# A linear graph pass with its normalisation step regrouped: square on ScalarE, one factor and offset for edges and nodes, a bf16 bias product

## The chip, the cores and the metric

The kernel runs on one core of a Trainium2 chip. A core has TensorE (PE, with its weight loads as PEld), VectorE (DVE), ScalarE (ACT), GpSimd (POOL) and SyncE (SP), which here only issues DMAs. Each engine works through a queue of its own in order; they meet at semaphores. The metric is the device time of one execution of the whole kernel in microseconds, lower is better.

## What is computed

Four graph layers with 128 features on 100,000 nodes and 50,000 edges sorted by destination, each behind a layer norm and a ReLU. The change is in the third one, and prepares what the fourth reads:

```python
h = jnp.maximum(_layernorm(x, axis=-1), 0.0)
x = x + _L2_gnn_ref(h, edge_index, edge_weight, L2_gnn_W, L2_gnn_b)
h = jnp.maximum(_layernorm(x, axis=-1), 0.0)
x = x + _L3_gnn_ref(edge_index, h)

def _L2_gnn_ref(x, edge_index, edge_weight, W, b):
    row, col = (edge_index[0], edge_index[1])
    msgs = edge_weight[:, None] * x[row]
    agg = jax.ops.segment_sum(msgs, col, num_segments=x.shape[0])
    return agg @ W.T + b
```

The layer norm of a row x with mean m and variance v, behind a ReLU, is max(r x + s, 0) with r = 1/sqrt(v + eps) and s = -m r. The fourth layer also scales each node's row by the inverse root of its degree.

## The kernel before

The program is a row of passes, one after the other with a barrier between them: constants (`load_constants`), a plan, two convolution passes, the filter pass and its node part, then `linear_pass` (about 3331 to 4053 us of the profiled execution) and `last_pass`. The other paths (`edge_pass`, `node_pass`) are not taken for these inputs.

`linear_pass` walks over 196 steps (`STEPS`). One step is 512 nodes (T = 4 tiles of 128 rows) and 256 edges (B = 2 blocks of 128). All engines run the same schedule, made by `Rounds.run`: in round r each engine executes its list of stages in the order of the list, and a stage with lag d works on step r - d. The first and last rounds are written out; those between are a hardware loop of 8 rounds a turn. With A = L = 8, NODE is 8. Buffers have 2, 4 or 8 slots, and a semaphore per stage counts the steps done.

What happens to an edge block: GpSimd gathers the source rows (`gather`, L1798) into `stage`; VectorE takes `bn_stats` of each block (`measure`, lag 0, L1828), the difference of the half means (`subtract_halves`, lag 1, L1837) and its square (`square_gap`, lag 1, L1841); GpSimd adds the half sums (`add_halves`, L1809 and L1810); VectorE adds square and inner sums (`variance`, lag 2, L1848); ScalarE takes the root (`root`, lag 3, L1896); VectorE inverts (`invert`, lag 4, L1854, six columns: two edge blocks and four node tiles) and makes the edges' offset (`edge_shift`, lag 4, L1858); ScalarE normalises (`relu`, lag 5, L1903); TensorE transposes (`turn`, lag 6, L1938); ScalarE copies (`evacuate`, lag 7, L1910); TensorE multiplies by W (`weigh`, lag 8, L1946); ScalarE writes the weighted product into a ring in SBUF (`into_ring`, lag 9, L1915).

What happens to a node step: VectorE builds the 0/1 matrix that picks edges (`choose`, lag 15, L1295, called by `write_select`); TensorE writes the bias into a PSUM bank and adds eight products of that matrix with ring rows (`sums`, lag 16, L1954 and L1959); VectorE adds the old row (`finish`, lag 17, L1879); ScalarE copies the row's four extra columns, the inverse root of the degree among them (`inverse_root`, lag 17, L1923). The new row's statistics are taken in `measure` of the round after (lag 18, L1832, four tiles), together with the edges of that round, and go through the same stages. Then VectorE makes the two extra columns that the last pass reads, `factor` (lag 22, L1863: rstd times the inverse root) and `offset` (lag 22, L1867). SyncE stores the rows (`store`, lag 23) once `s_aux` says that both columns are there.

The bias product multiplies the fp32 identity with the fp32 bias, repeated over four tiles. In the filter pass biases are added another way: `load_constants` splits a bias into three bf16 parts, one on each of three partitions (`k.bias3`), and a product of a 3 x 128 tile of ones with it adds them up.

The order of VectorE's stages in a round is that of this list:

```python
rounds.run(dve, ((4, invert, NORMS), (1, subtract_halves, NORMS), (2, variance, NORMS), (NODE + L + 6, factor, STEPS),
                 (4, edge_shift, NORMS), (NODE + L - 1, choose, STEPS), (1, square_gap, NORMS), (NODE + L + 6, offset, STEPS),
                 (0, measure, NORMS), (NODE + L + 1, finish, STEPS)))
```

## Time and profile before

| what | value |
| --- | --- |
| time, median of 3 runs | 4638.57 us (4632.77 to 4647.48) |
| profiled execution: its time | 4638.36 us |
| profiled execution: its span in the trace | 4636.6 us |
| busy over the span | PE 89%, DVE 80%, ACT 67%, POOL 69% |
| TensorE's granted clock, mean | 0.948 of full |
| DVE select, L1295, all passes | 784 times, 1218 ns |
| PE bias product, L1954 | 392 instructions (2 for each of 196 steps), 219.3 us busy |

The profile's page gives busy time for each engine over the whole span and for 40 equal slices. Slices 29 to 35 are `linear_pass`. The timeline lists instructions by start; a line may stand for several of one kind (x2, x16), then its time is that of all of them. Instructions of one engine overlap in it by their pipelines, so the spacing of the starts is what an instruction costs its engine, and is shorter than its duration. A bracket at the end is the idle time before it and what ended it.

### The profile page before, as it was taken

The numbers are of one execution on the slowest core, as the hardware profiler recorded it, in microseconds if no ns is written. First come the engines' busy times: TensorE is split into PE (matmuls) and PEld (weight loads), VectorE is DVE, ScalarE is ACT, GpSimd is POOL, SyncE is SP. The second block draws the span as 40 slices with busy tenths as digits, with TensorE's granted clock in tenths as the row PEclk, the third lists the DMA queues.
The fourth block names the chain that finished last, engine by engine and source line by source line (L and its number), as shares of the span: only waits on it lengthen the run. The fifth ranks groups of instructions, "written<-read, shape, count | busy, mean of one in ns | idle before, by whom it ended". The sixth has DMA issues, their size and how long they took to land. (4 is left out here: it accounts for less than half of the span.)

```text
span 4636.6 us, 127807 instructions
## 1 busy us (share of the span) xinstructions
PE 4136.8 (89%) x29470; PEld 3517.8 (76%) x29471; DVE 3694.5 (80%) x12784; ACT 3111.1 (67%) x8656; POOL 3190.3 (69%) x3407
## 2 busy tenths in 40 slices
PE   2799999899999969888888868999699999969998
PEld 1799999899999967666666645666478888758886
DVE  5799999556666648777777758999789999958887
ACT  0799999644334427676666748999665555468886
POOL 1777777377777747888888864444588888477774
PEclk7799999899999978999999989999899999989999
DMA  1677777589999955666656659999868888779997
GB/s 43 188 245 243 247 244 244 176 246 271 268 263 271 265 154 96 92 94 92 92 92 92 93 72 259 295 299 298 217 153 197 194 197 194 186 191 249 251 249 188
DMA packets 1528947, 904.40 MB, mean 195 GB/s; under 512 B 142412, under 2 KB 1472367, under 8 KB 1528791
## 3 DMA queue, kind: packets, MB, share of 16 engines
q1 hardware_dynamic: 1409623, 745.99, 58.0%
q0 software_dynamic: 119168, 156.70, 19.7%
q8 instruction: 53, 0.87, 0.1%
q14 instruction: 103, 0.84, 0.1%
HBM read 550.85 MB, written 351.47 MB: 195 GB/s over the span
## 5 line engine op out<-in xcount | busy, mean ns | idle before, releaser
L1295 DVE TENSOR_TENSOR select<-lane,place 128x1024 f32<-128x1024 f32 x784 | 955.0, 1218 | 20.2 <-PEq L118 14.7
L635 POOL DMA_INDIRECT sums<-summed,sidx x392 | 643.7, 1642 | 126.9 <-issue 116.6
L1368 POOL DMA_INDIRECT stage<-x,src_col x392 | 442.5, 1129 | 281.1 <-ACT h L1468 140.9
L1798 POOL DMA_INDIRECT stage<-table,src_col x392 | 495.9, 1265 | 102.0 <-issue 84.0
L1638 POOL DMA_INDIRECT stage<-table,src_col x392 | 393.2, 1003 | 152.8 <-issue 147.9
L2006 POOL DMA_INDIRECT stage<-table,src_col x392 | 407.1, 1039 | 130.7 <-issue 128.0
L1736 PE MATMUL ps_c<-ring,select 128*128 x3136 | 479.9, 276 | 0.0
L1527 PE MATMUL ps_c<-ring,select 128*128 x3136 | 479.6, 276 | 0.0
L944 POOL TENSOR_TENSOR x<-x,bias 128x512 f32<-128x512 f32 x196 | 252.7, 1289 | 300.5 <-POOLq L58 300.5
L1959 PEld LDWEIGHTS ps_c<-ring,select 128*128 128x128 f32 x3136 | 381.9, 192 | 95.2 <-issue 95.2
L2070 PEld LDWEIGHTS ps_c<-ring,select 128*128 128x128 f32 x3136 | 382.4, 192 | 94.3 <-issue 94.3
L1736 PEld LDWEIGHTS ps_c<-ring,select 128*128 128x128 f32 x3136 | 414.9, 193 | 0.0
L1527 PEld LDWEIGHTS ps_c<-ring,select 128*128 128x128 f32 x3136 | 414.7, 193 | 0.0
L1692 ACT ACTIVATE ring<-ps_sum,share_col 128x128 f32 (+1 forms) x392 | 122.5, 364 | 432.9 <-PE ps_sum L1722 427.9
L1959 PE MATMUL ps_c<-ring,select 128*128 x3136 | 382.8, 275 | 0.4 <-DVE select L1295 0.4
L2070 PE MATMUL ps_c<-ring,select 128*128 x3136 | 383.0, 275 | 0.0
L1667 DVE TENSOR_TENSOR y<-ps_c,res 128x512 f32<-128x512 f32 x196 | 135.5, 691 | 307.6 <-PE ps_c L1736 305.7
L763 ACT ACTIVATE h<-rows,shift,rstd 128x128 f32<-128x128 f32 x392 | 171.8, 485 | 255.4 <-DVE shift L666 255.4
L2048 ACT ACTIVATE h<-node_x 128x128 f32<-128x128 f32 x784 | 319.9, 479 | 2.7 <-PE ps_c L2070 2.7
L1468 ACT ACTIVATE h<-node_x,shift,rstd 128x128 f32<-128x128 f32 x784 | 320.6, 482 | 0.0
L1734 PE MATMUL ps_c<-wt,h_t 128*128 128x128 f32 x1568 | 307.9, 278 | 6.7 <-ACT ring L1692 3.3
L2026 DVE SCALAR_TENSOR_TENSOR y<-ps_c,node_x 128x128 f32<-128x128 f32 x784 | 220.7, 344 | 115.3 <-PE ps_c L2070 104.2
(253 smaller groups left out, 11747.1 us busy)
## 6 DMA issues: line engine op xcount, KB each, us to landing
table<-y SPq DMA_DIRECT2D x390, 264.0 KB, 4.5
node_x<-table SPq DMA_DIRECT2D x390, 264.0 KB, 3.7
table<-y SPq DMA_DIRECT2D x390, 256.0 KB, 3.2
sums<-zeros SPq DMA_DIRECT2D x195, 264.0 KB
agg<-sums SPq DMA_DIRECT2D x195, 264.0 KB
node_x<-x SPq DMA_DIRECT2D x195, 256.0 KB, 2.9
node_x<-table SPq DMA_DIRECT2D x195, 256.0 KB
res<-x SPq DMA_DIRECT2D x195, 256.0 KB
```

The costliest lines, as they stand in the source:

```text
L635: pool.indirect_dma_start(out=sums, out_offset=bass.IndirectOffsetOnAxis(ap=sidx[:, s, q:q + 1], axis=0), in_=summed[:, s, q, :], in_offse ...
L1295: return v.tensor_tensor(select[:, slot, :, :], k.lane[:, :].unsqueeze(1).to_broadcast([P, T * B, P]), k.place[:, bass.ds(i * T * B, T * B ...
L1368: pool.indirect_dma_start(out=stage[:, s, q, :], out_offset=None, in_=table, in_offset=bass.IndirectOffsetOnAxis(ap=k.src_col[:, e * B + q ...
L1468: made = sc.activation(h[:, s % 2, j, :], x[:, (s - A) % 8, j, :], ACT.Relu, bias=shift[:, s, B + j:B + j + 1], scale=rstd[:, s, B + j:B + ...
L1527: last = t.matmul(where[:, j, :], select[:, s % 4, j * B + q, :], ring[:, bass.ds(places[j * B + q], D)], start=False, stop=(q == B - 1))
L1638: pool.indirect_dma_start(out=stage[:, s, q, :], out_offset=None, in_=table, in_offset=bass.IndirectOffsetOnAxis(ap=k.src_col[:, e * B + q ...
L1736: last = t.matmul(where[:, j, :], select[:, s % 4, j * B + q, :], ring[:, bass.ds(places[j * B + q], D)], start=False, stop=(q == B - 1))
L1798: pool.indirect_dma_start(out=stage[:, s, q, :], out_offset=None, in_=table, in_offset=bass.IndirectOffsetOnAxis(ap=k.src_col[:, e * B + q ...
L1959: last = t.matmul(where[:, j, :], select[:, s % 4, j * B + q, :], ring[:, bass.ds(places[j * B + q], D)], start=False, stop=(q == B - 1 an ...
L2006: pool.indirect_dma_start(out=stage[:, s, q, :], out_offset=None, in_=table, in_offset=bass.IndirectOffsetOnAxis(ap=k.src_col[:, e * B + q ...
L2048: made = sc.activation(h[:, s % 4, j, :], x[:, s, j, 0:D], ACT.Relu, bias=x[:, s, j, AUX + 2:AUX + 3], scale=x[:, s, j, AUX + 1:AUX + 2])
L2070: last = t.matmul(where[:, j, :], select[:, s % 4, j * B + q, :], ring[:, bass.ds(places[j * B + q], D)], start=False, stop=(q == B - 1 an ...
```

## The change

VectorE no longer squares the gap: ScalarE does, with one activation over six columns, at the end of its round behind `root`. `factor` and `edge_shift` are replaced by one `scale` over six columns: rstd times a tile `ones_inv`, whose two edge columns are 1 and whose four node columns are the inverse roots, copied there by ScalarE. One `offset` over six columns replaces the two offset computations (edges and nodes); it stands at lag 4 behind `measure`. ScalarE then copies the node columns of both into the row to be stored (`into_rows`, lag 22), and gives `s_aux`. So VectorE issues five small instructions a round in place of seven, and ScalarE four more: `square_gap`, one more copy in `inverse_root`, and two in `into_rows`. `relu` takes scale and bias from the new tiles and waits for the new `offset`. The bias product takes three bf16 rows and `ones3` in place of the fp32 identity; `load_constants` splits five biases in place of four.

VectorE, one round of the loop in `linear_pass`, before: the small operations stand ahead of and behind `select` (the matrix of `choose`); `gap`, `square`, `var`, `std` and `rstd` are the steps of the norm, `eshift` the edges' offset.

```order
L1854 RECIPROCAL rstd<-std 128x6
L1836 REGISTER_ALU
L1837 TENSOR_TENSOR gap<-stats 128x6
L1848 TENSOR_TENSOR var<-square,inner 128x6
L1863 TENSOR_TENSOR y<-rstd,y 128x4
L1858 SCALAR_TENSOR_TENSOR eshift<-both,rstd 128x2
L1295 ISA
L1295 TENSOR_TENSOR select<-lane,place 128x1024
L1841 SCALAR_TENSOR_TENSOR square<-gap 128x6
L1867 SCALAR_TENSOR_TENSOR y<-both,y 128x4
L1828 BN_STATS stats<-stage 128x6 x2
```

The same engine and place in the changed kernel:

```order
L1854 RECIPROCAL rstd<-std 128x6
L1838 REGISTER_ALU
L1841 TENSOR_TENSOR gap<-stats 128x6
L1848 TENSOR_TENSOR var<-square,inner 128x6
L1295 ISA
L1295 TENSOR_TENSOR select<-lane,place 128x1024
L1863 REGISTER_ALU
L1864 TENSOR_TENSOR factor<-rstd,ones_inv 128x6
L1830 BN_STATS stats<-stage 128x6 x2
L1834 BN_STATS stats<-y 128x6 x4
L1868 SCALAR_TENSOR_TENSOR shift<-both,factor 128x6
L1880 TENSOR_TENSOR y<-ps_c,node_x 128x4x128
```

Between `var` and `select` nothing is computed any more, one product stands behind `select`, and the offset has moved behind the statistics, right ahead of the row sum.

ScalarE, the end of one round of the loop and the start of the next, before:

```order
L1903 ACTIVATE plain<-stage,eshift,rstd 128x128 x2
L1896 ACTIVATE std<-var,eps 128x6
L1923 ACTIVATE y<-node_x 128x4x4
L1915 ISA
```

The same in the changed kernel:

```order
L1915 ACTIVATE plain<-stage,shift,factor 128x128 x2
L1897 ACTIVATE std<-var,eps 128x6
L1900 REGISTER_ALU
L1903 ACTIVATE square<-gap 128x6
L1937 ACTIVATE ones_inv<-node_x 128x4
L1938 ACTIVATE y<-node_x 128x4x4
L1907 ACTIVATE y<-factor 128x4
L1908 ACTIVATE y<-shift 128x4
L1927 ISA
```

Four small activations have come in ahead of the wait with which the next round begins; no load of an activation table stands among them.

```diff
--- before.py
+++ after.py
@@ -138,14 +138,14 @@
     k.f1, k.f1_t = k.sb("f1", [P, R]), k.sb("f1_t", [R, P])
     k.f1_bias = k.sb("f1_bias", [P, 1])
     k.o1_bias = k.sb("o1_bias", [P, 1])
-    k.ones3, k.bias3 = k.sb("ones3", [3, P], BF16), k.sb("bias3", [3, 4, D], BF16)
+    k.ones3, k.bias3 = k.sb("ones3", [3, P], BF16), k.sb("bias3", [3, 5, D], BF16)
     k.conv_bias, parts = k.sb("conv_bias", [P, 1]), k.own("conv_bias_parts", [P, 2])
     k.raw = k.own("raw", [P, len(mats), P])
-    part, rest3 = k.own("part", [3, 3, 4, D], BF16), k.own("rest3", [3, 2, 4, D])
+    part, rest3 = k.own("part", [3, 3, 5, D], BF16), k.own("rest3", [3, 2, 5, D])
     s_third = k.sem("s_third")
     s_const, s_load, s_pe, s_sum = k.sem("s_const"), k.sem("s_load"), k.sem("s_pe"), k.sem("s_sum")
     psw = k.ps_a
-    k.B3 = {m: k.bias3[:, n, :] for n, m in enumerate(rows[4:8])}
+    k.B3 = {m: k.bias3[:, n, :] for n, m in enumerate(rows[4:9])}
     k.W = {m: k.wt[:, n, :] for n, m in enumerate(mats)}
     k.B = {m: k.bias[:, n, :] for n, m in enumerate(rows)}
     k.B["L0_0"], k.B["L0_1"] = k.bias[:, len(rows), :], k.bias[:, len(rows) + 1, :]
@@ -204,7 +204,7 @@
                                         ALU.add).then_inc(s_sum, 1)
             dve.wait_ge(s_sum, n_mats + 4)
 
-            whole, v, link = k.bias[0:3, 4:8, :], nc.vector, Chain(dve, s_third, None)
+            whole, v, link = k.bias[0:3, 4:9, :], nc.vector, Chain(dve, s_third, None)
             dve.wait_ge(s_const, 6)
             link(v.memset(k.ones3[:, :], 1.0))
             link(v.tensor_copy(part[:, 0, :, :], whole))
@@ -1757,7 +1757,7 @@
     stats = sb("stats", [P, 4, rows, 6])
     gap, square, inner, var = (sb(n, [P, 2, rows]) for n in ("gap", "square", "inner", "var"))
     both, rstd = sb("both", [P, 8, rows]), sb("rstd", [P, 4, rows])
-    std, eshift = sb("std", [P, 2, rows]), sb("eshift", [P, 2, B])
+    std, ones_inv, factor, shift = sb("std", [P, 2, rows]), sb("ones_inv", [P, 8, rows]), sb("factor", [P, 4, rows]), sb("shift", [P, 4, rows])
     s_got = [k.lasting_sem(f"{name}_got{s}") for s in range(8)]
     s_x = [k.sem(f"{name}_x{s}") for s in range(4)]
     s_stored = [k.sem(f"{name}_stored{s}") for s in range(8)]
@@ -1765,8 +1765,11 @@
      s_inv, s_factor, s_aux) = (k.sem(f"{name}_{n}") for n in (
          "preset", "stats", "gap", "square", "both", "var", "std", "rstd", "shift", "relu", "edge_turned", "plain_t", "edge_product", "edges", "select",
          "product", "y", "inv", "factor", "aux"))
-    bias = k.B["L2_gnn_b"]
-    EDGE, NODE = 0, A
+    bias = k.B3["L2_gnn_b"]
+    EDGE, NODE, BEHIND = 0, A, A + L + 2
+
+    def has_nodes(n):
+        return not isinstance(n, int) or 0 <= n - BEHIND < STEPS
 
     with nc.Block() as block:
         @block.sync
@@ -1805,7 +1808,6 @@
                     pool.wait_ge(s_var, n - 1)
                 if known(n, 8):
                     pool.wait_ge(s_shift, n - 7)
-                    pool.wait_ge(s_aux, min(max(n - 7 - (A + L + 2), 0), STEPS))
                 p.tensor_tensor(inner[:, s % 2, :], stats[:, s % 4, :, 2], stats[:, s % 4, :, 5], ALU.add)
                 p.tensor_tensor(both[:, s, :], stats[:, s % 4, :, 1], stats[:, s % 4, :, 4], ALU.add).then_inc(s_both, 1)
 
@@ -1834,11 +1836,9 @@
 
             def subtract_halves(n, s):
                 dve.wait_ge(s_stats, n + 1)
+                if known(n, 2):
+                    dve.wait_ge(s_square, n - 1)
                 v.tensor_tensor(gap[:, s % 2, :], stats[:, s % 4, :, 1], stats[:, s % 4, :, 4], ALU.subtract).then_inc(s_gap, 1)
-
-            def square_gap(n, s):
-                dve.wait_ge(s_gap, n + 1)
-                v.scalar_tensor_tensor(square[:, s % 2, :], gap[:, s % 2, :], D / 4, gap[:, s % 2, :], ALU.mult, ALU.mult).then_inc(s_square, 1)
 
             def variance(n, s):
                 dve.wait_ge(s_both, n + 1)
@@ -1850,21 +1850,22 @@
             def invert(n, s):
                 dve.wait_ge(s_std, n + 1)
                 if known(n, 4):
+                    dve.wait_ge(s_factor, n - 3)
+                v.reciprocal(rstd[:, s % 4, :], std[:, s % 2, :]).then_inc(s_rstd, 1)
+
+            def scale(n, s):
+                dve.wait_ge(s_rstd, n + 1)
+                if has_nodes(n):
+                    dve.wait_ge(s_inv, n - BEHIND + 1)
+                if known(n, 4):
                     dve.wait_ge(s_relu, n - 3 if not isinstance(n, int) else min(n - 3, STEPS))
-                v.reciprocal(rstd[:, s % 4, :], std[:, s % 2, :]).then_inc(s_rstd, 1)
-
-            def edge_shift(n, s):
-                dve.wait_ge(s_rstd, n + 1)
-                v.scalar_tensor_tensor(eshift[:, s % 2, :], both[:, s, 0:B], -0.5, rstd[:, s % 4, 0:B], ALU.mult, ALU.mult).then_inc(s_shift, 1)
-
-            def factor(i, s):
-                dve.wait_ge(s_rstd, i + A + L + 3)
-                dve.wait_ge(s_inv, i + 1)
-                v.tensor_tensor(y[:, s, :, AUX + 1], rstd[:, (s + A + L + 2) % 4, B:rows], y[:, s, :, AUX], ALU.mult).then_inc(s_factor, 1)
-
-            def offset(i, s):
-                dve.wait_ge(s_factor, i + 1)
-                v.scalar_tensor_tensor(y[:, s, :, AUX + 2], both[:, (s + A + L + 2) % 8, B:rows], -0.5, y[:, s, :, AUX + 1], ALU.mult, ALU.mult).then_inc(s_aux, 1)
+                if known(n - BEHIND, 4):
+                    dve.wait_ge(s_aux, n - BEHIND - 3)
+                v.tensor_tensor(factor[:, s % 4, :], rstd[:, s % 4, :], ones_inv[:, s, :], ALU.mult).then_inc(s_factor, 1)
+
+            def offset(n, s):
+                dve.wait_ge(s_factor, n + 1)
+                v.scalar_tensor_tensor(shift[:, s % 4, :], both[:, s, :], -0.5, factor[:, s % 4, :], ALU.mult, ALU.mult).then_inc(s_shift, 1)
 
             def choose(i, s):
                 if known(i, 4):
@@ -1878,11 +1879,11 @@
                     dve.wait_ge(s_stored[s], uses(i - 8, s, 8, 1))
                 v.tensor_tensor(y[:, s, :, 0:D], bank(k.ps_c, s), x[:, s % 4, :, 0:D], ALU.add).then_inc(s_y, 1)
 
+            v.memset(ones_inv[:, :, :], 1.0).then_inc(s_preset, 1)
             v.memset(stats[:, :, :, :], 0.0).then_inc(s_preset, 1)
-            dve.wait_ge(s_preset, 1)
-            rounds.run(dve, ((4, invert, NORMS), (1, subtract_halves, NORMS), (2, variance, NORMS), (NODE + L + 6, factor, STEPS),
-                             (4, edge_shift, NORMS), (NODE + L - 1, choose, STEPS), (1, square_gap, NORMS), (NODE + L + 6, offset, STEPS),
-                             (0, measure, NORMS), (NODE + L + 1, finish, STEPS)))
+            dve.wait_ge(s_preset, 2)
+            rounds.run(dve, ((4, invert, NORMS), (1, subtract_halves, NORMS), (2, variance, NORMS), (NODE + L - 1, choose, STEPS),
+                             (4, scale, NORMS), (0, measure, NORMS), (4, offset, NORMS), (NODE + L + 1, finish, STEPS)))
 
         @block.scalar
         @k.only("sorted")
@@ -1895,12 +1896,23 @@
                     act.wait_ge(s_rstd, n - 1)
                 sc.activation(std[:, s % 2, :], var[:, s % 2, :], ACT.Sqrt, bias=k.eps[:, 0:1], scale=1.0 / D).then_inc(s_std, 1)
 
+            def square_gap(n, s):
+                act.wait_ge(s_gap, n + 1)
+                if known(n, 2):
+                    act.wait_ge(s_var, n - 1)
+                sc.activation(square[:, s % 2, :], gap[:, s % 2, :], ACT.Square, scale=D ** 0.5 / 2).then_inc(s_square, 1)
+
+            def into_rows(i, s):
+                act.wait_ge(s_shift, i + BEHIND + 1)
+                sc.activation(y[:, s, :, AUX + 1], factor[:, (s + BEHIND) % 4, B:rows], ACT.Copy)
+                sc.activation(y[:, s, :, AUX + 2], shift[:, (s + BEHIND) % 4, B:rows], ACT.Copy).then_inc(s_aux, 1)
+
             def relu(e, s):
                 act.wait_ge(s_shift, e + 1)
                 if known(e, 2):
                     act.wait_ge(s_eturned, e - 1)
                 for q in range(B):
-                    made = sc.activation(plain[:, s % 2, q, :], stage[:, s, q, 0:D], ACT.Relu, bias=eshift[:, s % 2, q:q + 1], scale=rstd[:, s % 4, q:q + 1])
+                    made = sc.activation(plain[:, s % 2, q, :], stage[:, s, q, 0:D], ACT.Relu, bias=shift[:, s % 4, q:q + 1], scale=factor[:, s % 4, q:q + 1])
                 made.then_inc(s_relu, 1)
 
             def evacuate(e, s):
@@ -1920,10 +1932,13 @@
                 act.wait_ge(s_x[s % 4], uses_last(i, s, 4))
                 if known(i, 8):
                     act.wait_ge(s_stored[s], uses(i - 8, s, 8, 1))
+                act.wait_ge(s_factor, i + BEHIND - 7)
+                act.wait_ge(s_preset, 2)
+                sc.activation(ones_inv[:, (s + BEHIND) % 8, B:rows], x[:, s % 4, :, AUX], ACT.Copy)
                 sc.activation(y[:, s, :, AUX:W], x[:, s % 4, :, AUX:W], ACT.Copy).then_inc(s_inv, 1)
 
             rounds.run(act, ((EDGE + 9, into_ring, STEPS), (EDGE + 7, evacuate, STEPS), (EDGE + 5, relu, STEPS),
-                             (3, root, NORMS), (NODE + L + 1, inverse_root, STEPS)))
+                             (3, root, NORMS), (1, square_gap, NORMS), (NODE + L + 1, inverse_root, STEPS), (NODE + L + 6, into_rows, STEPS)))
 
         @block.tensor
         @k.only("sorted")
@@ -1951,7 +1966,7 @@
                 places = ring_places(nc, k, i)
                 if known(i, 2):
                     pe.wait_ge(s_y, i - 1)
-                t.matmul(where, k.ident[:, :], bias.unsqueeze(1).to_broadcast([P, T, D]), start=True, stop=False, skip_group_check=True)
+                t.matmul(where, k.ones3[:, :], bias.unsqueeze(1).to_broadcast([3, T, D]), start=True, stop=False, skip_group_check=True)
                 pe.wait_ge(s_select, i + 1)
                 pe.wait_ge(s_edges, i + LEAD if not isinstance(i, int) else min(i + LEAD, STEPS))
                 for j in range(T):
```

## Rows read from the trace of the kernel before

**Rows 1.** Busy time by engine, 3400 to 4050 us (us, PE, PEld, DVE, ACT, POOL, PEclk, DMA, GB/s).

```profile
3400.00:4050.00 650.00, 647.41 (x4504) 536.59 (x4502) 649.00 (x2832) 363.92 (x1282) 517.38 (x728) 1.00 0.84 194
```

**Rows 2.** Waits, 3400 to 4050 us (waiting <- releaser: total us, times, longest).

```profile
ACT ring L1915 <- PE ps_sum L1946: 250.3, 178, 2.1
...
ACT y L1923 <- DMA table<-y: 24.5, 30, 3.1
...
PEld ps_c L1954 <- DVE y L1879: 11.6, 44, 0.3
```

**Rows 3.** Timeline, VectorE, one round of the loop (start us, us, what).

```profile
3702.88 0.67 DVE L1879 TENSOR_TENSOR y<-ps_c,node_x 128x512 f32<-128x512 f32 x1
3703.47 0.18 DVE L1854 RECIPROCAL rstd<-std 128x6 f32<-128x6 f32 x1
3703.57 0.13 DVE L1837 TENSOR_TENSOR gap<-stats 128x6 f32<-128x6 f32 x1
3703.61 0.16 DVE L1848 TENSOR_TENSOR var<-square,inner 128x6 f32<-128x6 f32 x1
3703.69 0.17 DVE L1863 TENSOR_TENSOR y<-rstd,y 128x4 f32<-128x4 f32 x1
3703.77 0.15 DVE L1858 SCALAR_TENSOR_TENSOR eshift<-both,rstd 128x2 f32<-128x2 f32 x1
3703.84 1.22 DVE L1295 TENSOR_TENSOR select<-lane,place 128x1024 f32<-128x1024 f32 x1
3704.97 0.16 DVE L1841 SCALAR_TENSOR_TENSOR square<-gap 128x6 f32<-128x6 f32 x1
3705.05 0.16 DVE L1867 SCALAR_TENSOR_TENSOR y<-both,y 128x4 f32<-128x4 f32 x1
3705.12 0.48 DVE L1828 BATCH_NORM_STATS2 stats<-stage 128x6 f32<-128x128 f32 x2
...
3706.29 0.67 DVE L1879 TENSOR_TENSOR y<-ps_c,node_x 128x512 f32<-128x512 f32 x1
```

**Rows 4.** Timeline, VectorE, an early round without L1863 and L1867.

```profile
3395.77 0.67 DVE L1879 TENSOR_TENSOR y<-ps_c,node_x 128x512 f32<-128x512 f32 x1
...
3396.51 0.16 DVE L1848 TENSOR_TENSOR var<-square,inner 128x6 f32<-128x6 f32 x1
3396.58 0.16 DVE L1858 SCALAR_TENSOR_TENSOR eshift<-both,rstd 128x2 f32<-128x2 f32 x1
...
3399.03 0.67 DVE L1879 TENSOR_TENSOR y<-ps_c,node_x 128x512 f32<-128x512 f32 x1
```

**Rows 5.** Timeline, TensorE, two rounds after the last gather.

```profile
4004.03 1.02 PE L1954 MATMUL ps_c<-bias,ident 128*128 128x512 f32 x2
...
4004.89 1.95 PE L1959 MATMUL ps_c<-ring,select 128*128 x16
...
4007.34 1.02 PE L1954 MATMUL ps_c<-bias,ident 128*128 128x512 f32 x2
```

**Rows 6.** Groups by line, TensorE: a bias product in bf16, filter pass.

```profile
L831 PE MATMUL ps_c<-bias,ones 3*128 3x256 bf16 x196 | 55.8, 285 | 0.0
```

**Rows 7.** Timeline, ScalarE, the same round of the loop.

```profile
3703.82 0.62 ACT L1915 ACTIVATE ring<-ps_sum,weight_col 128x128 f32 x2 [1.34 <-PE ps_sum L1946]
...
3705.37 0.30 ACT L1896 ACTIVATE std<-var,eps 128x6 f32<-128x6 f32 x1
3705.71 0.22 ACT L1923 ACTIVATE y<-node_x 128x16 f32<-128x16 f32 x1
```

**Rows 8.** Timeline, GpSimd: second gather of an early round, then of a loop round.

```profile
3397.25 1.45 POOL L1798 DMA_INDIRECT stage<-table,src_col  x1 [0.30 <-issue]
...
3700.88 1.60 POOL L1798 DMA_INDIRECT stage<-table,src_col  x1 [0.30 <-issue]
```

**Rows 9.** Timeline, VectorE, at the start: the last step of the bias split.

```profile
26.66 0.74 DVE L217 SCALAR_TENSOR_TENSOR bias<-part,ident,rest 3x512 bf16<-3x512 bf16 x1
```

**Rows 10.** Busy time in the filter pass, columns as in rows 1.

```profile
1960.00:2060.00 100.00, 87.12 (x491) 66.24 (x492) 78.13 (x424) 69.44 (x211) 82.34 (x59) 0.90 0.61 93
```

## The prediction, made before the changed kernel was run

> **What bounds the kernel now.** The page's 40 slices show where `linear_pass` stands and that nearly all its engines are busy, so a share of busy time decides nothing. Three views do. The busy time by stretch [rows 1] gives VectorE 649.0 of 650 us and TensorE 647.4, GpSimd 517 and ScalarE 364: two candidates, VectorE and TensorE, and much room on ScalarE. The waits [rows 2] show who is early. ScalarE waits 250 us for TensorE's edge product, so it runs ahead. TensorE waits for VectorE's `y` 44 times, 11.6 us in all, ahead of its bias product, and VectorE does not wait for TensorE at all. The timeline says how much there is between them. One round of VectorE [rows 3] goes from `finish` at 3702.88 to `finish` at 3706.29, 3.41 us, without a gap. TensorE's own round shows where it runs free, behind the last gather, where VectorE has less to do and leaves it behind: bias product at 4004.03 and at 4007.34 [rows 5], 3.31 us. So VectorE's round is the limit, and TensorE is 0.10 us behind it: an edit of VectorE's list alone could win at most that 0.10 us.
>
> GpSimd fills a round too, but by waiting within an instruction: the second gather takes 1.60 us in a round of 3.41 us and 1.45 us in one of 3.26 us [rows 8]. It starts inside `select` and shrinks with VectorE's round, so it follows and does not lead.
>
> **VectorE: two small operations fewer.** In [rows 3] the starts of the small operations are 0.10, 0.04, 0.08, 0.08 and 0.07 us apart (reciprocal to gap, to var, to L1863, to L1858, to `select`), and behind `select` 0.08 and 0.07 (square, L1867, statistics). A small operation costs its spacing, 0.07 to 0.08 us, and not its 0.15 us. The changed round has five of them in place of seven. It is not wider work that counts: six columns or two, the spacing is the same. So a round costs 3.41 - 0.15 = 3.26 us. The trace of before has that round: the early ones, in which L1863 and L1867 do not run yet, hold five small operations, both statistics, `select` and `finish`, and go from 3395.77 to 3399.03, 3.26 us [rows 4], with gathers beside them. The two that are dropped act in 196 rounds, of which the last five are chains between engines and not full rounds: 191 x 0.15 = 28.7 us gained. Bounds: 0.04 us a piece (gap to var) gives 191 x 2 x 0.04 = 15.3 us, 0.10 us (reciprocal to gap) 38.2 us. I take 0.075, the spacing of the very operations that go and of the whole round in [rows 4].
>
> The new product waits for four things (rstd, the node columns, `relu`, the stored columns), all three or more rounds old save rstd, which was made ahead of `select`, 1.1 us before. The new offset waits for the product across the statistics, 1.2 us. Queued behind both is only VectorE's own round. The moved offset comes at 2.6 us into the round (counted from the reciprocal) where L1858 was at 0.3 us. Its readers are `relu` and `into_rows` on ScalarE, below.
>
> **The square on ScalarE.** `variance` now waits for ScalarE: gap in VectorE's round r, square on ScalarE, sum in round r + 1. ScalarE's order puts the square behind ring, copy, `relu` and root. It begins a round when the last offset is there and copied, about at the start of VectorE's next round, and reaches the square 1.55 + 0.3 us later [rows 7]. VectorE asks for it 3.26 us after the gap. Slack 1.3 us, so nothing is waited for. ScalarE loses its lead of about a round. TensorE's `turn` and `weigh` read what ScalarE made in the round before, with more than 1 us to spare, and the gather waits for the `relu` of eight steps back.
>
> **ScalarE: four activations more.** From the ring's first start at 3703.82 to root at 3705.37 is 1.55 us, to `inverse_root` 1.89, and that lasts 0.22 [rows 7]: 2.11 us a round. Six spacings now stand between root and the next ring where two stood. The nearest rows for one are the length of the small copy, 0.22, and the space from root to copy, 0.34 us. Then the round is 1.55 + 6 x 0.22 = 2.87 or 1.55 + 6 x 0.34 = 3.59 us. I take 0.22, since the new ones are small copies like L1923 and three of the four have no wait that can come late. 2.87 lies under 3.26 and costs nothing; the other end is a rival.
>
> The Trainium skill speaks against this part. "ScalarE: Activation LUTs", Rules for kernel authors, budgets some 0.3 us for each activation beside the elements. With it ScalarE's round would be about 1.55 + 6 x 0.3 = 3.35 us, over VectorE's 3.26. The row of 0.22 us speaks against the rule, the spacing of 0.34 us for it; no row here shows five small ones in a line.
>
> **The bias product.** Before, it holds TensorE from 4004.03 to 4004.89 [rows 5], 0.86 us. After, it is one bf16 instruction of 512 columns. The trace has one of 256 columns at 285 ns [rows 6]; the new one costs between that and twice that. TensorE's round is 3.31 - 0.86 + 0.285 to 0.57 = 2.74 to 3.02 us. Under 3.26 in either case, so by itself this part gives nothing; what it does is take away the 3.31 that would have stopped VectorE's gain at 0.10 us a round. TensorE then waits 0.2 to 0.5 us a round for `y`.
>
> **What it costs.** `load_constants` works on 5 x 128 in place of 4 x 128 columns in eight operations; the last takes 0.74 us [rows 9], a quarter more of eight such is at most 1.5 us, and the casts are shorter: 1.1 us, on the path. At the pass's end the last norm's square crosses to ScalarE and back and two copies stand ahead of the last store: three small activations at 0.22 to 0.34, 0.7 to 1.0 us; I take 0.9. The stores are released by ScalarE and somewhat later in a round; SyncE's loads behind them have rounds to spare. The copy L1923 waited 30 times for an older store, 24.5 us [rows 2]; ScalarE coming later in the round makes that rarer.
>
> **Sum.** -28.7 + 1.1 + 0.9 = -26.7 us against the profiled execution's 4638.4 us, which is the median of the runs to 0.2 us: 4612 us, 0.6% less. The parts' ends give 4638.4 - 38.2 + 1.8 = 4602 and 4638.4 - 15.3 + 2.5 = 4625.6 us.
>
> **Rivals.** (1) *ScalarE becomes the bound.* Every engine waits for ScalarE once its round is over 3.26 us, at a spacing of 0.285 us; over 0.31 us it is slower than before. At 0.34 us: 3.59 - 3.41 = 0.18 x 191 = 34 us more, 4675 us. For it: the space of 0.34 us in [rows 7], and that the new chain ends in a wait for VectorE's offset. Against it: the copy's 0.22 us, and that the 0.34 us stood ahead of an operation that waits for DMAs. (2) *The same by the rule of 0.3 us*, as a mechanism: six spacings between 0.285 and 0.31 us, a round of about 3.35 us, gain 0.06 x 191 = 11 us, 4629 us. The page named above gives it. (3) *TensorE's clock falls.* It was granted in full in [rows 1] with TensorE busy all the time; in the filter pass, 87% busy, it was 0.90 of full [rows 10]. After the change TensorE is 84 to 93% busy. At 3.02 / 0.90 = 3.36 us it would set the round again and leave 0.05 x 191 = 10 us, 4630 us; at 2.74 / 0.90 = 3.04 us it costs nothing. The Trainium skill, "TensorE: Matmul & The Clock Gate", Part 1, says that idle time throttles the array to the lower of two levels, and would make this likelier than the rows do. (4) *The gain does not come*, as GpSimd's round is fixed at 3.41 us and not stretched: then 4640 us. [rows 4, 8] speak against it.
>
> **Chances.** Forecast 77% (4602 to 4626), rival 1 7%, rival 2 6%, rival 3 6%, rival 4 4%. The forecast's time is given. The range must leave out 2 in 10 at most; it takes in rivals 2 and 3: 4600 to 4630. A difference under 0.3% (14 us) cannot be told from none. Faster: the forecast less its upper edge, 0.75. Slower: rival 1, 0.07. The rest, 0.18, is within.
>
> **What would show it.** On VectorE, `finish` to `finish` in the loop 3.26 us, five small operations 0.07 to 0.10 us apart, still no idle time. On TensorE, one bias instruction a step of some 0.4 us and idle time ahead of it, released by `y`. On ScalarE, no wait at the ring but one at `into_rows`, released by the offset, 0.3 us or more; if there is none, and VectorE waits for square or std, rival 1 or 2 holds. On GpSimd, a second gather of about 1.45 us. The granted clock in the stretch says whether rival 3 acts. The prediction is wrong if a small operation's spacing grows when a wait for another engine stands at it, for then two operations fewer do not give two spacings.

## The result, and the profile after

| | before | changed |
|---|---|---|
| median of 6 runs, us | 4636.23 (4632.68 to 4647.48) | 4610.42 (4599.42 to 4615.61) |
| profiled execution, us | 4638.36 | 4599.42 |
| its span, us | 4636.6 | 4597.7 |

The ratio of the times is 0.994, with an interval of 0.9927 to 0.9953: 0.6% less, about 26 us. The forecast was 4612 us, 26.7 us less. The profiled execution happened to be the lowest of the six runs, so its 38.9 us must not be read as the gain. Three pieces make it up (the 0.4 us that the barrier between the passes took longer are left out):

- 12 us lie ahead of the linear pass. Its first gather starts at 3332.2 us before and at 3320.2 after, and nothing of the change stands there but a bias split that is 0.8 us longer. In the profiles of all kernels below, the first reciprocal of the pass starts anywhere from 3332 to 3362 us, whatever the kernel. That is scatter between executions.
- 23 us lie in the linear pass, from its first gather to its last reciprocal: 720.8 us before, 697.8 after.
- 4 us lie in `last_pass`, from its first gather to the end of the span: 4636.6 - 4063.0 = 573.6 us before and 4597.7 - 4028.4 = 569.3 us after. Its gathers, before and after:

```profile
L2006 POOL DMA_INDIRECT stage<-table,src_col x392: 947/952/1993, 4063.0 to 4588.3; - x196
...
L2021 POOL DMA_INDIRECT stage<-table,src_col x392: 947/952/1951, 4028.4 to 4551.4; - x196
```

The code of `last_pass` is the same in both kernels. Even so this piece is not plain scatter: it takes 573.7 to 576.5 us in the four profiles of kernels with all seven operations (before, e3, e4, e11 below), 564.2 to 571.5 us in the nine with the regrouped step, and 569.3 us both times that the changed kernel was profiled. What shortens it is open.

Because of the scatter ahead of the pass, the experiments are read in two measures: the time, and the **pass**, the stretch on VectorE from the first reciprocal to the last `finish`. Its ends come from the groups of these two lines. The columns are the number of instructions, their shortest, median and longest in ns, and the first and last start. Before:

```profile
L1854 DVE RECIPROCAL rstd<-std x214: 165/178/191, 3345.8 to 4053.0; 128x6 f32<-128x6 f32 x107
...
L1879 DVE TENSOR_TENSOR y<-ps_c,node_x x196: 665/672/678, 3385.7 to 4049.0; 128x512 f32<-128x512 f32 x196
```

After:

```profile
L1854 DVE RECIPROCAL rstd<-std x214: 172/176/192, 3333.7 to 4018.0; 128x6 f32<-128x6 f32 x107
...
L1880 DVE TENSOR_TENSOR y<-ps_c,node_x x196: 675/679/693, 3375.8 to 4014.3; 128x512 f32<-128x512 f32 x196
```

The pass takes 4049.0 - 3345.8 = 703.2 us before and 4014.3 - 3333.7 = 680.6 us after: 22.6 us less. From first to last `finish` it is 663.3 and 638.6 us.

**The loop.** One round of the changed loop, timeline of VectorE and ScalarE (it answers [rows 3, 7]):

```profile
3689.39 0.68 DVE L1880 TENSOR_TENSOR y<-ps_c,node_x 128x512 f32<-128x512 f32 x1
3689.99 0.18 DVE L1854 RECIPROCAL rstd<-std 128x6 f32<-128x6 f32 x1
3690.09 0.12 DVE L1841 TENSOR_TENSOR gap<-stats 128x6 f32<-128x6 f32 x1
...
3690.13 0.15 DVE L1848 TENSOR_TENSOR var<-square,inner 128x6 f32<-128x6 f32 x1
3690.20 1.22 DVE L1295 TENSOR_TENSOR select<-lane,place 128x1024 f32<-128x1024 f32 x1
3690.80 1.48 POOL L1801 DMA_INDIRECT stage<-table,src_col  x1 [0.30 <-issue]
3691.34 0.17 DVE L1864 TENSOR_TENSOR factor<-rstd,ones_inv 128x6 f32<-128x6 f32 x1
3691.37 0.30 ACT L1897 ACTIVATE std<-var,eps 128x6 f32<-128x6 f32 x1
...
3691.56 0.20 ACT L1903 ACTIVATE square<-gap 128x6 f32<-128x6 f32 x1
3691.66 0.20 ACT L1937 ACTIVATE ones_inv<-node_x 128x4 f32<-128x4 f32 x1
3691.75 0.21 ACT L1938 ACTIVATE y<-node_x 128x16 f32<-128x16 f32 x1
...
3692.60 0.14 DVE L1868 SCALAR_TENSOR_TENSOR shift<-both,factor 128x6 f32<-128x6 f32 x1
3692.66 0.68 DVE L1880 TENSOR_TENSOR y<-ps_c,node_x 128x512 f32<-128x512 f32 x1
3692.77 0.21 ACT L1907 ACTIVATE y<-factor 128x4 f32<-128x4 f32 x1 [0.81 <-DVE shift L1868]
3692.88 0.19 ACT L1908 ACTIVATE y<-shift 128x4 f32<-128x4 f32 x1
```

`finish` to `finish` is 3.27 us where [rows 3] has 3.41. VectorE has five small operations, no gap, and the second gather is back at 1.48 us. On ScalarE the small activations start 0.10 us apart, and only then does it wait for the offset.

The waits from 3400 to 4020 us (it answers [rows 2]):

```profile
ACT y L1907 <- DVE shift L1868: 168.7, 191, 1.7
...
PEld ps_c L1969 <- DVE y L1880: 93.6, 182, 1.2
...
DVE var L1848 <- POOL both L1812: 3.9, 9, 0.4
```

The waits at the ring and at the older store are gone. ScalarE and TensorE both wait for VectorE in nearly every round, and VectorE waits only nine times, for `both`. Those nine are rounds of a state that turns out to matter. TensorE in the same stretch, by window and by group (they answer [rows 1, 5]):

```profile
3400.00:4020.00 620.00, 562.99 (x4266) 477.18 (x4266) 614.34 (x2446) 440.23 (x2045) 486.72 (x725) 1.00 0.87 203
...
L1969 PE MATMUL ps_c<-bias,ones 3*128 3x512 bf16 x188 | 72.3, 384 | 51.6 <-DVE y L1880 51.3 <-issue 0.2
```

TensorE is 91% busy at a granted clock of 1.00, the upper of its two levels (2.4 GHz), and the bias product takes 384 ns.

**What the sum did not have.** Among the 195 rounds, `finish` to `finish`, the single round of [rows 3] is not the mean. Before, 134 rounds take 3.40 to 3.42 us, but 40 take 3.56 to 3.64, two in each turn of eight of the hardware loop: the loop's mean is 3.457 us. After, 161 rounds take 3.27 or 3.28 us and the loop has no long ones, but the first fifteen do: 4.62, thirteen of 3.81, 3.99 us. Timeline of the changed kernel, GpSimd and VectorE, in one of those:

```profile
3411.89 0.20 POOL L1812 TENSOR_TENSOR both<-stats 128x6 f32<-128x6 f32 x1
...
3412.13 0.17 DVE L1848 TENSOR_TENSOR var<-square,inner 128x6 f32<-128x6 f32 x1 [0.43 <-POOL both L1812]
...
3412.21 1.22 DVE L1295 TENSOR_TENSOR select<-lane,place 128x1024 f32<-128x1024 f32 x1
...
3412.25 2.01 POOL L1801 DMA_INDIRECT stage<-table,src_col  x1 [0.16 <-issue]
```

`select` starts 0.04 us ahead of the first gather, and the gather takes 2.01 us. This is so 17 times in a row, three times ahead of the first `finish` and in fourteen of the fifteen long rounds; in the fifteenth it ends. In the kernel before, L1858 stood between `var` and `select`. The same place there:

```profile
3378.43 0.17 DVE L1848 TENSOR_TENSOR var<-square,inner 128x6 f32<-128x6 f32 x1 [1.84 <-POOL both L1810]
...
3378.51 0.15 DVE L1858 SCALAR_TENSOR_TENSOR eshift<-both,rstd 128x2 f32<-128x2 f32 x1
...
3378.55 0.97 POOL L1798 DMA_INDIRECT stage<-table,src_col  x1 [0.16 <-issue]
3378.58 1.23 DVE L1295 TENSOR_TENSOR select<-lane,place 128x1024 f32<-128x1024 f32 x1
```

Here the gather starts 0.03 us ahead of `select` and takes 0.97 us. The Trainium skill, "SBUF — State Buffer", in its section on the two separate sides, says that VectorE and GpSimd share a port pair that is granted to one of them for a whole instruction, so that the other stands until it ends. The rows agree in one direction: the gather that starts behind `select` takes 1.04 us more than the one ahead of it, a little less than the 1.18 us of `select` that were left. They do not show the other direction: with the gather ahead, `select` takes 1.23 us, no longer than its usual 1.22. No `select` of the pass takes over 1.23 us, before or after.

The state holds itself. `both` comes after the second gather, `var` starts 0.04 us after `both` has ended and `select` 0.08 us after that, while the next first gather starts 0.16 us after `both` has ended. Both starts hang on the same event, so `select` wins by 0.04 us again, and VectorE idles 0.43 us a round. It ends at the first turn of the hardware loop, in the changed kernel:

```profile
3431.19 0.17 DVE L1848 TENSOR_TENSOR var<-square,inner 128x6 f32<-128x6 f32 x1 [0.43 <-POOL both L1812]
...
3431.31 0.97 POOL L1801 DMA_INDIRECT stage<-table,src_col  x1 [0.16 <-issue]
...
3431.43 1.23 DVE L1295 TENSOR_TENSOR select<-lane,place 128x1024 f32<-128x1024 f32 x1
```

```profile
L1295 DVEq FUSED_REGOPS  x160: 80/80/93, 3431.3 to 3951.6; - x160
```

### The profile page after: what moved, and what is told of

It reads as the page before. It is cut to its first block and busy times, and to the rows that moved or that the text cites. A ratio compares the mean times of both kernels' runs of the same rounds, so it can differ in the third digit from the quotient of the medians.

```text
span 4597.7 us, 128506 instructions
## 1 busy us (share of the span) xinstructions
PE 4061.1 (88%) x29274; PEld 3468.3 (75%) x29275; DVE 3657.5 (80%) x12393; ACT 3192.4 (69%) x9458; POOL 3174.0 (69%) x3407
## 5 line engine op out<-in xcount | busy, mean ns | idle before, releaser
L1801 POOL DMA_INDIRECT stage<-table,src_col x392 | 476.1, 1215 | 100.4 <-issue 100.3
L1638 POOL DMA_INDIRECT stage<-table,src_col x392 | 393.5, 1004 | 152.8 <-issue 147.3
L2021 POOL DMA_INDIRECT stage<-table,src_col x392 | 404.7, 1032 | 131.1 <-issue 129.0
L1527 PE MATMUL ps_c<-ring,select 128*128 x3136 | 479.4, 275 | 0.0
L1736 PE MATMUL ps_c<-ring,select 128*128 x3136 | 478.3, 275 | 0.0
L2085 PEld LDWEIGHTS ps_c<-ring,select 128*128 128x128 f32 x3136 | 382.2, 192 | 94.3 <-issue 94.3
L1527 PEld LDWEIGHTS ps_c<-ring,select 128*128 128x128 f32 x3136 | 414.4, 192 | 0.0
L1736 PEld LDWEIGHTS ps_c<-ring,select 128*128 128x128 f32 x3136 | 413.2, 192 | 0.0
L1974 PE MATMUL ps_c<-ring,select 128*128 x3136 | 404.5, 282 | 0.9 <-DVE select L1295 0.9
L1974 PEld LDWEIGHTS ps_c<-ring,select 128*128 128x128 f32 x3136 | 367.1, 192 | 45.6 <-issue 45.6
L2085 PE MATMUL ps_c<-ring,select 128*128 x3136 | 382.8, 275 | 0.0
```

The source lines that it names most:

```text
L1527: last = t.matmul(where[:, j, :], select[:, s % 4, j * B + q, :], ring[:, bass.ds(places[j * B + q], D)], start=False, stop=(q == B - 1))
L1638: pool.indirect_dma_start(out=stage[:, s, q, :], out_offset=None, in_=table, in_offset=bass.IndirectOffsetOnAxis(ap=k.src_col[:, e * B + q ...
L1736: last = t.matmul(where[:, j, :], select[:, s % 4, j * B + q, :], ring[:, bass.ds(places[j * B + q], D)], start=False, stop=(q == B - 1))
L1801: pool.indirect_dma_start(out=stage[:, s, q, :], out_offset=None, in_=table, in_offset=bass.IndirectOffsetOnAxis(ap=k.src_col[:, e * B + q ...
L1974: last = t.matmul(where[:, j, :], select[:, s % 4, j * B + q, :], ring[:, bass.ds(places[j * B + q], D)], start=False, stop=(q == B - 1 an ...
L2021: pool.indirect_dma_start(out=stage[:, s, q, :], out_offset=None, in_=table, in_offset=bass.IndirectOffsetOnAxis(ap=k.src_col[:, e * B + q ...
```

## The experiments

The theory after the result (A): the changed kernel's round is right, and it loses about 10 us in the first rounds, since `select` now starts ahead of the gather. The rivals: the long rounds are a matter of filling the pipeline (B), and it is the bias product, not the two operations, that brought the gain (C).

**e1: the factor ahead of `select`.** One small operation is put back between `var` and `select`.

```diff
-(2, variance, NORMS), (NODE + L - 1, choose, STEPS), (4, scale, NORMS), (0, measure, NORMS)
+(2, variance, NORMS), (4, scale, NORMS), (NODE + L - 1, choose, STEPS), (0, measure, NORMS)
```

> The changed kernel with one stage moved on VectorE: the product factor = rstd x ones_inv stands ahead of select again, as L1863 and L1858 did before, so that 0.15 us and not 0.08 us lie between var and select. Theory A (a race of 0.04 us): in the changed kernel's first 17 rounds with a select, select starts 0.04 us before GpSimd's first gather and the gather then takes 2.01 us in place of 0.97; with the factor between, the gather starts first, takes 0.97 us, and no round of 3.81 us is left; time 8 to 11 us below the changed kernel's, about 4601 us, its loop still at 3.27 us. Rival B (the 3.81 us rounds come from ScalarE or TensorE filling up late, as the square and the copies now wait for VectorE): the rounds of 3.81 us stay and the time is the changed kernel's, 4610 us.

Measured: 4625.04 us, ratio 0.9975 [0.9961, 0.9989], pass 697.4 us. The rounds of 3.81 us are gone, so the mechanism of A holds and B falls. The total of A was wrong: the loop's rounds went from 3.27 up to 3.33 to 3.69 us. A round of e1, VectorE:

```profile
3600.74 0.15 DVE L1848 TENSOR_TENSOR var<-square,inner 128x6 f32<-128x6 f32 x1
3600.81 0.16 DVE L1864 TENSOR_TENSOR factor<-rstd,ones_inv 128x6 f32<-128x6 f32 x1
3600.95 1.23 DVE L1295 TENSOR_TENSOR select<-lane,place 128x1024 f32<-128x1024 f32 x1
```

Between factor and `select` are 0.14 us where 0.08 stand in the rounds that are written out ahead of the loop. Those rounds stayed at 3.27 us, so the loss belongs to the loop. The queue's steps between `var` and `select` account for it. All 160 rounds of the loop have the register step of `choose`. In 80 of them it is the only one, as here, and they take 3.33 to 3.35 us. In 40 a register step for the factor's waits is added (3.45 to 3.47 us). In 20 there are two of these and a semaphore step (3.62 or 3.63 us), and in the last 20 one register step more (3.68 or 3.69 us). In the changed kernel the factor's steps lie behind the long `select`, and the loop's rounds stay at 3.27 and 3.28 us.

**e2: the changed kernel with the fp32 bias product.**

```diff
-t.matmul(where, k.ones3[:, :], bias.unsqueeze(1).to_broadcast([3, T, D]), start=True, stop=False, skip_group_check=True)
+t.matmul(where, k.ident[:, :], bias.unsqueeze(1).to_broadcast([P, T, D]), start=True, stop=False, skip_group_check=True)
```

> The changed kernel with the bias product in fp32 by the identity as before (one part undone). Theory: TensorE's own round is 3.31 us and takes over from VectorE's 3.27, so the loop goes at 3.31 us, VectorE waits for TensorE's product once its lead of one round is used up (3.3 us / 0.04 us a round, some 80 rounds), and the time is 3 to 7 us above the changed kernel's, 4613 to 4618 us. Rival (the bf16 product is where the gain comes from): the time goes back to before's, 4636 us.

Measured: 4611.83 us, ratio 0.9943 [0.9927, 0.9959], pass 687.3 us, 6.7 more than with the bf16 product. The rounds stay at 3.275 us in the mean for 79 rounds behind the long ones. Then, as expected after some 80, the turns of eight take over TensorE's pace: 3.310 us a round, in each turn to the end of the loop. Of the 6.7 us, 2.7 lie in the loop and 4.0 in the last twenty rounds. The time does not show them: the ratio is the changed kernel's 0.994.

**e3: the kernel before with the bf16 bias product alone.** `bias3` gets its fifth row, and `linear_pass` takes `k.B3` with `ones3`, as in the change.

> The kernel before with the bf16 bias product alone. Theory: VectorE's round stays 3.41 us, TensorE idles some 0.6 us ahead of each bias product, and the time is that of before plus about 1 us for the longer split at the start: 4637 us, not to be told from 4636. Rival (TensorE was the bound): up to 10 us or more below.

Measured: 4639.76 us, ratio 1.0004 [0.9994, 1.0015], pass 703.5 us against 703.2. The product alone brings nothing, and e2 has 15.9 of the 22.6 us in the pass without it, at the same ratio of the times. C falls. What the product does in the changed kernel is small: it lets the later rounds go at 3.275 in place of 3.31 us.

**e4: the kernel before with `select` right behind `var`.** L1863 and L1858 move behind it; all seven operations stay.

```diff
-(2, variance, NORMS), (NODE + L + 6, factor, STEPS), (4, edge_shift, NORMS), (NODE + L - 1, choose, STEPS), (1, square_gap, NORMS)
+(2, variance, NORMS), (NODE + L - 1, choose, STEPS), (NODE + L + 6, factor, STEPS), (4, edge_shift, NORMS), (1, square_gap, NORMS)
```

> The kernel before with the same seven small operations on VectorE, only that L1863 and L1858 stand behind select and not ahead of it, so 0.08 us lie between var and select. Theory A (the race): the first rounds with a select go at 3.81 us or more as in the changed kernel, with a first gather of 2.0 us, and the time is 6 to 11 us above before's, 4642 to 4647 us, though nothing is added. Rival B (the slow rounds need the square on ScalarE): no round of 3.8 us, 4636 us.

Measured: 4639.01 us, ratio 1.0008 [0.9997, 1.0019], pass 708.0 us, 4.8 more. The time does not show the loss of 6 to 11 us that theory A expected; the pass shows why it is smaller. The long start costs 9.4 us and the loop gives 4.9 us back. The long start appears in the old kernel too: 4.58, twelve rounds of 3.80 to 3.82, 3.96 and 4.05 us. Its timeline has the same order as the changed kernel:

```profile
3391.78 0.17 DVE L1848 TENSOR_TENSOR var<-square,inner 128x6 f32<-128x6 f32 x1 [0.47 <-POOL both L1810]
3391.86 1.22 DVE L1295 TENSOR_TENSOR select<-lane,place 128x1024 f32<-128x1024 f32 x1
3391.91 2.01 POOL L1798 DMA_INDIRECT stage<-table,src_col  x1 [0.16 <-issue]
```

And the loop loses its rounds of 3.56 to 3.64 us; its rounds stand at 3.42 to 3.44. So both effects come from what stands in the row of short operations ahead of `select`. A long round of the kernel before shows it, VectorE:

```profile
3461.53 0.16 DVE L1848 TENSOR_TENSOR var<-square,inner 128x6 f32<-128x6 f32 x1
3461.70 0.17 DVE L1863 TENSOR_TENSOR y<-rstd,y 128x4 f32<-128x4 f32 x1
3461.78 0.15 DVE L1858 SCALAR_TENSOR_TENSOR eshift<-both,rstd 128x2 f32<-128x2 f32 x1
3461.97 1.22 DVE L1295 TENSOR_TENSOR select<-lane,place 128x1024 f32<-128x1024 f32 x1
```

`var` to L1863 is 0.17 us where [rows 3] has 0.08, and L1858 to `select` 0.19 where it has 0.07: 0.21 us more in this round. The register steps are the cause here too. Where L1863's wait is one of them (ALU_OP) and not a plain semaphore step, the round is long, in all 40 cases and in no other round of the loop:

```profile
L1862 DVEq EVENT_SEMAPHORE  x156: 21/21/21, 3399.3 to 4053.0; - x156
L1862 DVEq ALU_OP  x40: 40/40/40, 3433.9 to 3966.5; - x40
...
L1295 DVEq FUSED_REGOPS  x160: 80/80/93, 3434.2 to 3983.7; - x160
```

**e5: the changed kernel with the square back on VectorE**, behind `select`.

```diff
-(NODE + L - 1, choose, STEPS), (4, scale, NORMS)
+(NODE + L - 1, choose, STEPS), (1, square_gap, NORMS), (4, scale, NORMS)
```

> The changed kernel with the square back on VectorE, behind select, so six small operations in place of five. Theory (an operation costs its spacing of 0.075 us): the loop's round goes from 3.275 to 3.35 us, the time from 4610 to about 4624 us. The rounds of 3.8 us at the start stay, as select still follows var. Rival (the gain came from the order alone, that is from semaphore and register steps now hidden behind select): the loop stays at 3.28 to 3.30 us, 4611 to 4614 us.

Measured: 4638.87 us against 4652.48 for the kernel before on the same chip, ratio 0.9971 [0.9958, 0.9983]; pass 694.8 us, 14.2 more; loop round 3.35 us, 0.075 more, which is one spacing.

**e6: eight more small activations a round** on ScalarE, into a tile that nobody reads.

```diff
+for extra in range(8):
+    sc.activation(idle[:, s, extra, :], x[:, s % 4, :, AUX], ACT.Copy)
```

> The changed kernel with eight more small copies (128x4) on ScalarE in each node step, into a tile that nobody reads. In the changed kernel's trace ScalarE's small activations start 0.10 us apart and ScalarE waits 1.0 us a round for VectorE's offset. Theory: eight of them take 0.8 us of that wait, the loop stays at 3.275 us and the time at 4610 us. Rival (the 0.22 us of my prediction, the length of one): 1.8 us a round, ScalarE's round becomes about 4.0 us and sets the pace, 4750 us. With the 0.3 us of the Trainium skill (ScalarE: Activation LUTs, Rules for kernel authors) it would be 4.7 us a round and about 4880 us.

Measured: 4621.14 us against 4652.48 for the kernel before on the same chip, ratio 0.9946 [0.9928, 0.9964]; pass 680.7 us, loop rounds unchanged at 3.27 and 3.28 us. ScalarE's list in the changed kernel and here (timeline of e6, and its window):

```profile
3689.96 0.89 ACT L1940 ACTIVATE idle<-node_x 128x4 f32<-128x4 f32 x8
...
3450.00:3950.00 500.00, 462.89 (x3517) 392.68 (x3516) 500.00 (x1986) 480.72 (x2904) 426.50 (x612) 1.00 0.89 206
```

Eight starts take 0.8 us (3689.96 to the next copy at 3690.75): 0.10 us each. ScalarE is busy 481 of 500 us, the wait for the offset has gone from the list, and VectorE has not noticed.

**e9: gap between `var` and `select`.** This puts back what keeps the gather ahead, by an operation with one wait in place of the factor.

```diff
-(1, subtract_halves, NORMS), (2, variance, NORMS), (NODE + L - 1, choose, STEPS)
+(2, variance, NORMS), (1, subtract_halves, NORMS), (NODE + L - 1, choose, STEPS)
```

> The changed kernel with VectorE's subtraction (gap) moved from ahead of var to behind it, so that it stands between var and select; nothing is added. Theory: var to select becomes 0.12 us or more, GpSimd's first gather starts ahead of select, the rounds of 3.81 us are gone; gap waits for little, so the loop stays at 3.28 us (the factor at this place cost up to 0.4 us a round in some rounds, by the four things that it waits for). Time 4600 to 4603 us. Rival: whatever stands between var and select exposes its semaphore steps; then the loop's mean grows by 0.05 us or more, as with the factor there, and the time is 4610 us or above.

Measured: 4607.47 us, again against 4652.48, ratio 0.991 [0.9893, 0.9927]; pass 669.3 us, 11.3 less than the changed kernel; no long start, loop rounds 3.26 to 3.29 us. The theory holds.

**e10: the gap on GpSimd, half sums ahead of the gathers.** VectorE has four small operations left, in the order `var`, reciprocal, `select`. Cut from the edit:

```diff
+p.tensor_tensor(gap[:, s % 2, :], stats[:, s % 4, :, 1], stats[:, s % 4, :, 4], ALU.subtract)   # in add_halves, GpSimd
-rounds.run_straight(((-2, gather, STEPS), (1, add_halves, NORMS)))
+rounds.run_straight(((1, add_halves, NORMS), (-2, gather, STEPS)))
```

> The changed kernel with the subtraction moved to GpSimd, whose half sums now stand ahead of the gathers, and VectorE's order var, reciprocal, select. VectorE issues four small operations a round. Theory (VectorE is the bound, GpSimd only follows): the loop goes at 3.20 us, the reciprocal keeps var and select apart so that no round of 3.81 us is left, and the time is about 4588 us. Rival (GpSimd has no room): its own round is 2.78 us without blocking and 2.94 us with the subtraction; if its small operations are blocked by select too, it sets the pace at over 3.28 us and the time is 4610 us or more.

Measured: 4608.09 us against 4652.48, ratio 0.9904 [0.9884, 0.9924]; pass 670.5 us. Most rounds take 3.19 to 3.22 us as expected, but 34 take 3.3 to 5.0 us, so the whole is no better than e9. GpSimd and, from the waits, VectorE:

```profile
3602.26 0.50 POOL L1813 TENSOR_TENSOR gap<-stats 128x6 f32<-128x6 f32 x1
3602.72 0.20 POOL L1814 TENSOR_TENSOR inner<-stats 128x6 f32<-128x6 f32 x1
...
DVE stats L1833 <- DMA stage<-table,src_col: 3.9, 8, 1.1
```

The gap starts inside a `select`, ends 0.07 us behind it and takes 0.50 us, where its neighbour takes 0.20. From 3450 to 3950 us a gather lands too late for the statistics eight times. What sets off the irregular rounds is open.

**e11: the kernel before, only reordered.** All seven operations, in the order reciprocal, `var`, gap, `select`, L1863, L1858, square, L1867.

> The kernel before, all its seven small operations, in another order on VectorE: reciprocal, var, gap, select, L1863, L1858, square, L1867. In the trace of before two rounds in eight take 3.56 and 3.63 us and not 3.41, since the register and semaphore steps of L1863 and of select come among short operations. Theory: with those of L1863 and L1858 behind select they are hidden, and gap between var and select keeps the gather ahead of select; rounds of 3.42 us throughout, about 0.04 us less than before's mean of the loop, 6 to 9 us below before's time, with nothing taken out. Rival (only the number of operations counts): before's time.

Measured: 4649.52 us against 4648.90, ratio 0.9998 [0.9984, 1.0013]; pass 698.2 us, 5.0 less, and no round over 3.46 us but the first (3.54). The pass is shorter in the one profile, but the time does not show it, and the 6 to 9 us expected did not come. In this profile `last_pass` takes 576.5 us, 2.8 more than before; whether that goes with the kernel or is scatter is open.

**e12 and e13: the changed kernel and e9 again**, on the chip of e11.

> The changed kernel once more, on the same chip as the runs beside it, as their reference. Expected: ratio 0.994 to before, 17 rounds of 3.8 us or more at the start of the pass and 3.275 us after.

> The changed kernel with gap between var and select, once more, beside the changed kernel on one chip. Expected: 8 to 12 us below the changed kernel (17 rounds by 0.55 us), ratio to before about 0.992.

Measured, against 4648.90 for the kernel before: e12 4623.27 us, ratio 0.9948 [0.9929, 0.9966], pass 680.6 us with the same long start (4.62, thirteen of 3.8, 4.0 us). e13 4613.85 us, ratio 0.9921 [0.99, 0.9943], pass 669.4 us. The start of a round in e13:

```profile
3386.04 0.17 DVE L1848 TENSOR_TENSOR var<-square,inner 128x6 f32<-128x6 f32 x1 [0.69 <-POOL both L1812]
...
3386.17 0.97 POOL L1801 DMA_INDIRECT stage<-table,src_col  x1 [0.16 <-ACT plain L1915]
3386.21 1.22 DVE L1295 TENSOR_TENSOR select<-lane,place 128x1024 f32<-128x1024 f32 x1
```

`select` comes 0.04 us after the gather and not before it. In the pass the 11.2 us are the same in both pairs of profiles. In the time, e13 is 9 us below e12, with intervals against the kernel before that overlap, so its advantage over the changed kernel is shown by the traces and only made likely by the times. With e10, from which the times do not tell it apart, it is the best version found, 0.8 to 0.9% below the kernel before.

## Why the prediction was right, point by point

- **VectorE is the bound, at 0.075 us an operation: right.** The loop's typical round is 3.275 us for 3.26 forecast, and e5 puts one operation back for 0.075 us. That is shown.
- **191 rounds by 0.15 us, 28.7: the size was off, by two errors that partly cancel.** The term took one round for all. Before, the loop's mean is 3.457 us and not 3.41, since two rounds in eight are long; after, it is 3.275. So the loop gives 0.182 us a round, over 160 rounds 0.032 x 160 = 5.1 us more than the term has. Against it stand the first rounds: fifteen long ones cost 1.35 + 13 x 0.535 + 0.72 = 9.0 us over 3.275. 28.7 + 5.1 - 9.0 = 24.8 us, where 663.3 - 638.6 = 24.7 is measured from first to last `finish`. Some 2 us more are lost ahead of the first `finish` (39.9 us from the first reciprocal to it before, 42.1 after), where the first three of the 17 slow gathers stand. That leaves the 22.6 us of the pass. e9 and e13 remove the long start and gain 11.3 and 11.2 us in the pass, for 9.0 + 2.1. The step that failed is the sentence that the changed round is already in the trace as [rows 4]: it has the same number of operations, but L1858 stood between `var` and `select` there. And [rows 3] was one clean round of the loop, not its mean.
- **The time of 4612 us: met with luck.** In the profiles the pass gives 22.6 us, not 28.7, and the constants cost 0.8. `last_pass`, which the sum did not have at all, gives 4.3 us. 22.6 + 4.3 - 0.8 = 26.1 us, where the times show 26 and 26.7 was forecast. That the last term is a property of the kernels is likely from the thirteen profiles; its cause is open.
- **The prediction's own sign of being wrong**, a spacing that grows where a wait stands, did appear, though not in the changed kernel's loop: in the 40 long rounds before, and in every round of e1's loop. It grows by the queue's register steps, while no other engine is waited for.
- **TensorE and the bias product: right.** Alone nothing (e3). With the fp32 product the pass is 6.7 us longer, and once VectorE's lead is used up the turns of the loop go at 3.310 us a round, the 3.31 that [rows 5] gave as TensorE's own (e2). The product takes 384 ns, within 285 to 570. Its weight loads wait 93.6 us in 182 rounds, 0.51 us each, its products 51.3 us in 180, 0.28 each, where 0.2 to 0.5 was forecast.
- **ScalarE: right in effect, wrong in size.** It waits 168.7 us in 191 rounds for the offset, 0.88 us each, so its own round is, as an estimate, 3.27 - 0.88 = 2.4 us, where 2.87 was forecast. A small activation costs 0.10 us in a row and not 0.22: its length was taken for its spacing, the very error that was avoided on VectorE. Eight more (e6) still fit. Rivals 1 and 2 are out. The 0.3 us that the Trainium skill budgets for an activation ("ScalarE: Activation LUTs", Rules for kernel authors) is given there for one with a bias column. Of the small ones only the root has one, and the next starts 0.19 us behind it. The others, without, start 0.10 us apart, so the rule should not have been applied to them.
- **The clock: rival 3 is out.** 91% busy and 1.00 granted, beside the filter pass of [rows 10] with 87% and 0.90. At 1.00 the clock stood at the upper of its two levels all the time. The fall that "TensorE: Matmul & The Clock Gate" in the Trainium skill connects with idle time did not come with gaps as short as these, 0.2 to 0.5 us in each 3.3. So the page did not make the rival likelier, as the prediction has it.
- **Constants and tail.** L217 takes 0.87 us for 0.74 in [rows 9], and the chain of the split ends 0.8 us later, for 1.1 forecast:

```profile
27.33 0.87 DVE L217 SCALAR_TENSOR_TENSOR bias<-part,ident,rest 3x640 bf16<-3x640 bf16 x1
```

  From the last `finish` to the first gather of `last_pass` it is 13.9 us before and 14.0 after: of the 0.9 us forecast for the tail 0.1 appeared.
- **Rival 4** is out: the second gather shrank to 1.46 to 1.48 us with VectorE's round, as forecast. But GpSimd did become the engine that leads, in the first rounds only, by a mechanism that no rival named: the first gather held up by `select`.
- **The markers.** "Still no idle time" on VectorE was wrong for the first rounds (`var` <- `both`), right for the loop. No wait at the ring and one at `into_rows` of 0.3 us or more came as said, at 0.9 us.

## What to carry to other kernels

Count a row of small operations by the distance of their starts, and look at the distribution of rounds, not at one of them: here the loop had two long rounds in eight that one clean round hid. Compare the passes that the change does not touch, too: here one of them moved by 4 us and made the sum seem better than it was. When an operation is taken out, look at what it stood between: it may have been the 0.08 us that let another engine's transfer go first, and a cheap operation with few waits can take its place. In a hardware loop, steps with many waits belong behind a long instruction, where the queue's register steps for them are hidden.

## What the runs showed of the hardware that was not expected

- A gather on GpSimd takes 0.97 us when it starts 0.03 to 0.12 us ahead of a `select` of 1.22 us on VectorE, and 2.01 us when it starts 0.04 us behind it. `select` is not held up in either case. Where both starts hang on one event this repeats, at 3.81 us a round for 3.27. It ended at the hardware loop's first turn in the changed kernel (both profiles), in e2, e4, e5 and e6, in the changed kernel with the first register step between `var` and `select`; that it must always end there was not tried.
- Ahead of a long VectorE instruction, a row of short ones pays for queue steps that are otherwise hidden: 0.05 us a round on the loop's average before, and 0.06 to 0.4 us in the rounds of e1 over those of the changed kernel. They are the loop's register steps, 40 ns (ALU_OP) and 80 to 93 ns (FUSED_REGOPS) long; the rounds written out ahead of the loop have none and are not longer.
- A subtraction of 128x6 on GpSimd takes 0.50 us in the median of its 214 instances, and up to 1.30, where the addition behind it takes 0.20 (e10). Why is not shown.
